# Router logits in two passes of 16 columns, the output's bias product apart, and new orders in five queues

## The chip, the cores and the metric

The kernel runs on one NeuronCore of a Trainium2 chip (trn2). The metric is the device time of one execution in microseconds; its median over the runs is compared. TensorE (PE) multiplies matrices, PEld loads its stationary operands, VectorE (DVE), ScalarE (ACT) and GpSimd (POOL) work on elements, and SyncE (SP) issues DMAs. Each engine takes its instructions strictly in the order in which they are written, and waits between engines are waits on counting semaphores.

## The reference, cut to what matters

The input is `x` of 16 batches, 512 rows and 128 features, float32. Per batch:

```
n   = layernorm(x)
q,k,v = split(n @ w_qkv.T + b_qkv);  q = silu(q);  k = softmax(k over rows)
o   = layernorm(q @ (k.T @ v per head)) * ln_g + ln_b
y   = (o * sigmoid(gate(n))) @ w_out.T + b_out          # the output product and its bias
x1  = x + layernorm(y)
xf  = layernorm(x1)                                     # "features"
logits = rmsnorm(xf) @ router_w.T                       # 8 experts
top 2 experts per row; each expert takes at most 1280 rows, in row order
routed = weighted sum of the two experts' silu(xf @ rg) * (xf @ ru) @ rd
shared = silu(xf @ sg) * (xf @ su) @ sd                 # 1024 hidden features
out = x1 + layernorm(shared + routed)
```

## The kernel before

There are two stages, each a block in which every engine has a queue of its own, ending in a barrier. The change is in the first stage alone. It walks over the 16 batches (a batch is four tiles of 128 rows) and does attention, router, the placing of rows in experts' slots (scatters by indirect DMA from GpSimd) and the shared expert for half of the batches. The second stage does the routed experts, the other half of the shared expert, and the output. It begins by loading the first expert's rows from `slot_x`, which needs every scatter of the first stage.

Float32 products that must be exact to more than one pass gives are made of single-pass products of operands split in a high and a low part (`_hi`, `_lo`, type `fp32r`): `product` makes three passes of 512 columns (low weights times high rows, high times low, high times high). The shared expert's 1024 hidden features are eight chunks of 128. A pair of batches shares one turn of the eight chunks, four in each of its two steps: `gate(m, c)` and `up(m, c)` on TensorE, `silu` on ScalarE, `hidden` on VectorE, `high` (the copy to `h_hi`) on ScalarE, `low` on VectorE (on GpSimd for every fourth chunk), and `down` on TensorE. `gate`, `up` and the running sum of `down` have one PSUM bank each.

The router's logits are made in `logits` as three passes into the same 8 rows of the bank `kg_ps` (`wr_lo` times high, `wr_hi` times low, `wr_hi` times high), copied out by ScalarE (`logits_turned`), transposed back by four TensorE transposes (`logits_in_rows`) and copied to `lg` by VectorE (`logits_in`). The bank `kg_ps` serves the keys, the gate of attention and the logits, one after the other. `turn_ps` serves the transposed rows, the transposed features and the ranks; `small_ps` the transposed exponentials, the key-value products, the transposed outputs and the shared expert's rows; `oy_ps` the attention output and the output product. In `projected` the bias (`pick` times `bo_parts`, one pass of 512 columns) opens the sum, and eight float32 half passes of the output product follow.

The order is written out by hand: `step(h, i, q)` of each engine lists what the engine does in step `i`, and `live(lag)` says that a thing is done for batch `i - lag`. So in one step several batches are in hand: `live(-1)` the keys of the next batch, `live(0)` attention of this one, `live(2)` the router of the one two steps back, and chunks `(2, c)` and `(3, c)` of the shared expert. Steps -2 to 3 and 14 to 19 are written out, those between are a loop over pairs of steps. With a batch number known while building, a function checks each buffer (`ready`); in the loop only the waits that are not implied by another stand.

Functions of the steps that are spoken of below: `turn_features`, `weighted_x`, `key_values`, `gating`, `turn_exp`, `turn_output`, `shared_rows`, `ranks` on TensorE; `exponent` (the exponential of the keys, written to `ek_t`, with its sum), `exp_in` (the copy `ek`), `silu_of_q`, `squares_of_y` on ScalarE; `key_max`, `key_bias`, `gated_output` (writes `u`) on VectorE; `power_...` (a power of -0.5), `scatter`, `low` and `low_shared` on GpSimd. ScalarE has one activation table at a time: the exponential and Silu each bring an ACT_TABLE_LOAD in each step.

## Time and profile before

| | |
|---|---|
| median of 3 runs | 697.59 us (694.45 to 699.68) |
| profiled execution | 696.02 us |
| its span | 694.1 us |
| busy in the span | PE 91%, DVE 79%, ACT 69%, POOL 60% |
| mean granted TensorE clock | 0.969 of full speed |

The span goes from the first to the last instruction of the profiled execution, and the rest of its time lies around it. Busy shares are means over two stages with different limits, and TensorE's busy time counts pipelined matmuls to their modelled ends, so that small waits between them don't show in it.

### The profile page before, as it was taken

Reading aid. Unit: us, or ns where it says so; the run is one execution under the profiler, and the core shown is the slowest. Engines: PE = TensorE matmul, PEld = TensorE weight load, DVE = VectorE, ACT = ScalarE, POOL = GpSimd, SP = SyncE. Lnnn points to the kernel's source line nnn. Section 1 sums busy time; section 2 is a strip of 40 time slices with the busy share of each in tenths; the row PEclk is TensorE's granted clock in tenths of the full one; section 3 lists DMA queues with packets and bytes.
Section 4 is the critical chain, followed back from the end, with each engine's and each line's share of the span. In section 5 each row is a group of like instructions: output and inputs, shape, how many; then the busy total and the mean of one; then the engine's idle time right before and its main releaser. Section 6 shows DMA issues by size and latency. Waiting matters only on the chain.

```text
span 694.1 us, 14017 instructions
## 1 busy us (share of the span) xinstructions
PE 633.3 (91%) x3268; PEld 494.4 (71%) x3268; DVE 546.5 (79%) x1885; ACT 479.4 (69%) x1175; POOL 415.8 (60%) x378
## 2 busy tenths in 40 slices
PE   3679999999999999988399999999999899999990
PEld 1456777777777777755288888888888677777760
DVE  4659998888898988896167787778776499999993
ACT  2878888888888888753266676667666466666661
POOL 3427887777777778888315666766766533333331
PEclk9989999999999999999699999999999999999996
DMA  6812212222226000000122322332210222222221
GB/s 183 343 47 93 66 65 74 73 72 76 72 73 226 10 7 9 9 6 4 43 74 90 97 78 90 106 97 80 83 46 27 87 77 91 91 91 91 91 92 45
DMA packets 29909, 55.16 MB, mean 79 GB/s; under 512 B 6380, under 2 KB 13564, under 8 KB 29868
## 3 DMA queue, kind: packets, MB, share of 16 engines
q1 hardware_dynamic: 23212, 44.13, 19.3%
q0 software_dynamic: 6656, 10.57, 4.4%
q8 instruction: 16, 0.26, 0.2%
q14 instruction: 25, 0.20, 0.1%
HBM read 26.17 MB, written 31.78 MB: 83 GB/s over the span
## 4 chain that ended last, share of the span: by engine, by line
PE 37%; DVE 4%; issue 4%; ACT 2%; POOL 2%; DVEq 1%; DMA 0%; POOLq 0%; ACTq 0%
PE bank L1946 8%; PE bank L1947 8%; PE bank L1948 8%; PE bank L2013 3%; PE bank L2015 3%; PE bank L2014 3%; DVE z L1861 2%; PE bank L1941 1%; PE bank L1981 1%; DVE hid L1832 1%; ACT t_squares L1655 1%; POOL routed_y L1396 1%; DVE z L1851 1%; ACT y_t L1629 1%; PE bank L2042 0%
## 5 line engine op out<-in xcount | busy, mean ns | idle before, releaser
L414 POOL DMA_INDIRECT slot_x<-a_wide,a_slot_now x128 | 130.4, 1019 | 37.5 <-issue 37.0
L1396 POOL DMA_INDIRECT routed_y<-y_rows,dest x80 | 90.6, 1132 | 22.5 <-issue 17.9
L1576 ACT ACTIVATE gated<-bank 128x512 f32<-128x512 f32 (+1 forms) x96 | 50.6, 528 | 60.0 <-PE bank L1948 58.2
L1760 DVE TENSOR_TENSOR hid<-gated,bank 128x512 f32<-128x512 f32 (+1 forms) x96 | 57.2, 596 | 40.4 <-PE bank L1948 30.6
L1946 PE MATMUL bank<-xf_hi,xf_lo 128*128 128x512 f32 (+1 forms) x192 | 71.2, 371 | 1.4 <-DVE xf_lo L1751 1.4
L1693 POOL TENSOR_TENSOR h_lo<-hid,h_hi 128x512 fp32r<-128x512 f32 (+1 forms) x32 | 32.6, 1019 | 66.4 <-ACT h_hi L1583 63.3
L1720 POOL TENSOR_TENSOR h_lo<-hid,h_hi 128x512 fp32r<-128x512 f32 x24 | 33.6, 1399 | 63.3 <-ACT h_hi L1629 63.2
L1947 PE MATMUL bank<-xf_lo,xf_hi 128*128 128x512 f32 (+1 forms) x192 | 68.9, 359 | 0.0
L1948 PE MATMUL bank<-xf_hi 128*128 128x512 f32 (+1 forms) x192 | 68.9, 359 | 0.0
L1636 ACT ACTIVATE gated<-bank 128x512 f32<-128x512 f32 x64 | 38.0, 594 | 38.0 <-PE bank L2015 37.8
L1111 PE MATMUL bank<-xf_hi,s_lo 128*128 (+1 forms) x128 | 58.2, 455 | 4.1 <-DVE a_wide L1000 2.8
L1583 ACT ACTIVATE h_hi<-hid 128x512 fp32r<-128x512 f32 (+1 forms) x96 | 53.1, 553 | 4.8 <-DVE hid L1760 4.6
L1832 DVE TENSOR_TENSOR hid<-gated,bank 128x512 f32<-128x512 f32 x64 | 43.1, 680 | 16.2 <-POOL h_lo L1720 9.4
L2013 PE MATMUL bank<-xf_hi,s_lo 128*128 (+1 forms) x128 | 51.3, 401 | 0.2 <-DVE hid L1832 0.2
L1113 PE MATMUL bank<-xf_hi,s_hi 128*128 (+1 forms) x128 | 51.3, 401 | 0.0
L1112 PE MATMUL bank<-xf_lo,s_hi 128*128 (+1 forms) x128 | 51.0, 398 | 0.0
L2015 PE MATMUL bank<-xf_hi,s_hi 128*128 (+1 forms) x128 | 50.6, 396 | 0.0
L2014 PE MATMUL bank<-xf_lo,s_hi 128*128 (+1 forms) x128 | 50.6, 396 | 0.0
L1000 DVE TENSOR_TENSOR a_wide<-a_wide,bank 128x512 f32<-128x512 f32 x64 | 43.9, 685 | 8.4 <-POOL a_h_lo L404 3.2
L1629 ACT ACTIVATE h_hi<-hid 128x512 fp32r<-128x512 f32 x64 | 40.0, 625 | 13.9 <-DVE hid L1832 13.6
L553 ACT ACTIVATE a_wide<-bank 128x512 f32<-128x512 f32 x64 | 39.0, 610 | 12.7 <-DVE a_wide L1000 9.2
L461 ACT ACTIVATE a_scratch<-bank 128x128 f32<-128x128 f32 x128 | 33.9, 289 | 16.2 <-PE bank L1235 16.2
(212 smaller groups left out, 1963.5 us busy)
## 6 DMA issues: line engine op xcount, KB each, us to landing
routed_y<-shared SPq DMA_DIRECT2D x16, 512.0 KB, 3.8
routed<-routed_y SPq DMA_DIRECT2D x16, 512.0 KB, 3.4
slot_x<-a_wide SPq DMA_DIRECT2D x10, 524.0 KB, 6.2
xg<-slot_x SPq DMA_DIRECT2D x16, 262.0 KB, 2.7
res<-x SPq DMA_DIRECT2D x16, 256.0 KB, 3.0
out<-fin SPq DMA_DIRECT2D x16, 256.0 KB, 2.0
slot_x<-a_wide,a_slot_now POOLq DMA_INDIRECT x128
raw<-rg SPq DMA_DIRECT2D x8, 256.0 KB
```

The costliest lines, as they stand in the source:

```text
L414: g.indirect_dma_start(out=slot_x, out_offset=bass.IndirectOffsetOnAxis(ap=slot_now[q][:, c:c + 1], axis=0), in_=row_of(xf[q], c % J), in_ ...
L1111: mm(dst, s_lo[:, wa:wa + P], a_hi, start=start, stop=False)
L1113: return mm(dst, s_hi[:, wa:wa + P], a_hi, start=False, stop=stop)
L1396: g.indirect_dma_start(out=routed_y, out_offset=bass.IndirectOffsetOnAxis(ap=dest[k][:, j:j + 1], axis=0), in_=y_rows[k % 2][:, j * H:(j + ...
L1583: nc.scalar.activation(h_hi[c % RING][:, 0:n], hid[c % 2][:, 0:n], ACT.Copy).then_inc(R["r_hhi"], 1)
L1760: v.tensor_tensor(hid[c % 2][:, 0:n], gated[c % 2][:, 0:n], up_ps[c % 2][:, 0:n], ALU.mult).then_inc(R["r_hid"], 1)
L1946: mm(dst, w_lo[q][:, wa:wa + P], a_hi, start=start, stop=False)
L1947: mm(dst, w_hi[q][:, wa:wa + P], a_lo, start=False, stop=False)
L1948: return mm(dst, w_hi[q][:, wa:wa + P], a_hi, start=False, stop=stop)
L2013: mm(dst, s_lo[:, wa:wa + P], a_hi, start=start, stop=False)
L2014: mm(dst, s_hi[:, wa:wa + P], a_lo, start=False, stop=False)
L2015: return mm(dst, s_hi[:, wa:wa + P], a_hi, start=False, stop=stop)
```

## The change

The split router weights lie side by side in one tile of 16 columns (`wr_parts`: 8 high, 8 low). The first pass multiplies all 16 with the high rows, and the second the 8 high columns with the low rows, into the first 8 of the 16 PSUM rows. The 16 rows are copied out and transposed back, and VectorE adds the two groups of 8 while it reads them (a reduction in place of a copy). The output's bias product is a function of its own, `output_bias`, and is issued earlier than the output product. Setup work counts its semaphores in another way (`setup_dve`, `sd_done`). The order of the steps is new on TensorE, VectorE, ScalarE and GpSimd, and some waits in the loop go to other places.

```diff
-                    mm(kg_ps[0:E, :], wr_lo[:, :], hi, start=True, stop=False)
-                    mm(kg_ps[0:E, :], wr_hi[:, :], lo, start=False, stop=False)
-                    mm(kg_ps[0:E, :], wr_hi[:, :], hi, start=False, stop=True).then_inc(S["lgt_ps"], 1)
+                    mm(kg_ps[0:2 * E, :], wr_parts[:, :], hi, start=True, stop=False, skip_group_check=True)
+                    mm(kg_ps[0:E, :], wr_parts[:, 0:E], lo, start=False, stop=True,
+                       skip_group_check=True).then_inc(S["lgt_ps"], 1)
...
-                    copy(lgt[:, :], kg_ps[0:E, :]).then_inc(S["lgt"], 1)
+                    copy(lgt[:, :], kg_ps[0:2 * E, :]).then_inc(S["lgt"], 1)
...
-                        o = nc.tensor.transpose(kg_ps[:, j * E:(j + 1) * E], lgt[:, j * P:(j + 1) * P],
-                                                ident[0:E, 0:E])
+                        o = nc.tensor.transpose(kg_ps[:, j * 2 * E:(j + 1) * 2 * E], lgt[:, j * P:(j + 1) * P],
+                                                ident[0:2 * E, 0:2 * E])
...
-                    v.tensor_copy(lg[:, :], kg_ps[:, 0:J * E]).then_inc(S["lg"], 1)
+                    both = kg_ps[:, 0:2 * J * E].rearrange("p (j s e) -> p j s e", s=2, e=E)
+                    v.tensor_reduce(je(lg[:, :]), both.rearrange("p j s e -> p j e s"), AX.X,
+                                    ALU.add).then_inc(S["lg"], 1)
...
-                def projected(b):
-                    ready(pe, "u", b + 1)
+                def output_bias(b):
...
                     mm(oy_ps[:, :], pick[:, :], bo_parts[:, :].rearrange("p (o h) -> p o h", o=1)
                        .broadcast_to([LO + 1, J, H]), start=True, stop=False, skip_group_check=True)
+
+                def projected(b):
+                    ready(pe, "u", b + 1)
                     for j in range(J):
...
                 def gating(b):
-                    if isinstance(b, int):
-                        ready(pe, "exp", b + 1)
+                    ready(pe, "exp", b + 1)
+                    if isinstance(b, int):
...
-                sp.wait_ge(S["setup_dve"], 10)
+                sp.wait_ge(S["setup_dve"], 11)
```

The new steps in full order, in the diff's names (`(lag)` is the batch's distance, `(lag, c)` a chunk; first-time setup work is left out but for `low_shared`, `high_shared` and `centre_sd`):

```
TensorE: turn_features(2) weighted_x(0) gate(3,3) up(3,3) key_values(0) down(3,0) logits(2)
         gate(2,0) up(2,0) turn_xn(-1) logits_in_rows(2) attended(0) shared_rows(4, odd steps)
         keys(-1) gate(2,1) down(3,1) down(3,2) up(2,1) ranks(2) queries(-1) turn_output(0)
         gating(-1) gate(2,2) output_bias(0) down(3,3) up(2,2) turn_exp(-1) projected(0)
   before: down(3,0) gate(2,0) logits(2) up(2,0) turn_xn(-1) shared_rows(4) logits_in_rows(2)
         attended(0) keys(-1) gate(2,1) up(2,1) down(3,1) gate(2,2) ranks(2) queries(-1)
         turn_output(0) down(3,2) up(2,2) down(3,3) turn_exp(-1) projected(0, with its bias)
         turn_features(1) weighted_x(-1) gating(-1) key_values(-1) gate(2,3) up(2,3)
ScalarE: shared_out(4) squares_of_y(1) [high_shared(0)] features_high(2) gate_tanh(0) silu(3,3)
         normalise_x(-1) high(3,2) [high_shared(1), (2)] logits_turned(2) silu(2,0) high(3,3)
         weight_tanh(4) turned_xn(-1) squares_of_out(0) shared_in(4) silu(2,1) exponent(-1)
         high(2,0) affine_out(0) silu(2,2) silu_of_q(-1) high(2,1) exp_in(-1)
   before: silu_of_q(0) features_high(2) squares_of_y(1) high(3,2) gate_tanh(0) silu(3,3)
         normalise_x(-1) silu(2,0) logits_turned(2) high(3,3) turned_xn(-1) squares_of_out(0)
         high(2,0) silu(2,1) shared_in(4) exponent(-1) weight_tanh(3) affine_out(0) silu(2,2)
         shared_out(3) exp_in(-1) high(2,1)
GpSimd:  scatter(3: 6,7) low(3,3) power_out(0) [low_shared(0)] power_res(1) power_x(-2)
         scatter(2: 0) [low_shared(1), (2)] scatter(2: 1,2,3) power_y(0) scatter(2: 4,5)
   before: power_res(1) power_x(-2) scatter(2: 0,1,2,3) [low_shared(1)] power_y(0) scatter(2: 4,5)
         [low_shared(2)] scatter(2: 6) low(2,3) scatter(2: 7) power_out(-1) [low_shared(0)]
VectorE: gated_output(1) squared_scale(2) features(2) shift_of_x(-1) low(3,0) stats_of_x(-2)
         mean_square(2) hidden(3,2) low(3,1) variance_of_y(1) [centre_sd] weighted_x_in(0)
         features_low(2) one_over_sum(0) moments_of_x(-2) kv_scaled(0) hidden(3,3) kv_in_heads(0)
         add_residual(1) kv_centred(0) low(3,2) logits_in(2) stats_of_res(1) variance_of_x(-2)
         top_of(2) hidden(2,0) top_experts(2) variance_of_row(2) variance_of_out(0) key_max(-1)
         experts_in_rows(2) moments_of_res(1) one_hot(2) key_bias(-1) variance_of_res(1)
         logit_distance(3) chosen_experts(2) normalise_out(0) places_of(2) pick_places(2)
         weights_of(4) distance(2) slots_of(2) hidden(2,1)
```

VectorE's order before stands in its `step` above.

## Rows read from the trace of the kernel before

**Rows 1.** The page: its first line, and one group (busy us, mean ns).
```profile
span 694.1 us, 14017 instructions
...
L1000 DVE TENSOR_TENSOR a_wide<-a_wide,bank 128x512 f32<-128x512 f32 x64 | 43.9, 685 | 8.4 <-POOL a_h_lo L404 3.2
```

**Rows 2.** Table of windows: the first and the last of twelve.
```profile
core 0: us, PE busy (x) PEld busy (x) DVE busy (x) ACT busy (x) POOL busy (x), PEclk, DMA share, GB/s
...
71.00:88.00 17.00, 17.00 (x95) 12.61 (x95) 15.70 (x79) 14.53 (x39) 14.54 (x14) 1.00 0.24 76
...
258.00:275.00 17.00, 17.00 (x98) 12.88 (x97) 14.21 (x67) 15.07 (x38) 13.44 (x14) 1.00 0.04 10
```

**Rows 3.** Timeline of TensorE, two steps (start us, us, engine, line, operation).
```profile
148.33 0.19 PE L1310 MATMUL bank<-a_takenb,a_onesb 128*128 128x32 bf16 x1
...
159.21 0.39 PE L1284 MATMUL bank<-xf_hi,a_wr_lo 128*8 x1
...
159.44 0.40 PE L1285 MATMUL bank<-xf_lo,a_wr_hi 128*8 x1
...
161.14 0.41 PE L1297 MATMUL bank<-ident,a_lgt 8*128 8x8 f32 x4
...
167.65 0.48 PE L1111 MATMUL bank<-a_h_hi,s_lo 128*128 128x512 f32 x1
...
172.22 1.06 PE L1213 MATMUL bank<-a_ek,a_xn 128*128 128x128 f32 x8
...
184.38 0.19 PE L1310 MATMUL bank<-a_takenb,a_onesb 128*128 128x32 bf16 x1
```

**Rows 4.** Timeline of the start: GpSimd, VectorE, TensorE.
```profile
31.31 2.35 POOL L421 TENSOR_TENSOR s_lo<-shared,s_hi 128x1024 fp32r<-128x1024 f32 x1
...
31.38 2.31 DVE L732 SCALAR_TENSOR_TENSOR a_nmr<-a_mv,a_rs 128x4 f32<-128x4 f32 x1 [0.30 <-POOL a_rs L399]
...
42.07 1.64 POOL L399 TENSOR_TENSOR a_rs<-a_ve,mhalf 128x8 f32<-128x8 f32 x1
...
43.80 0.69 DVE L806 SCALAR_TENSOR_TENSOR a_wide<-a_tg,a_wide 128x512 f32<-128x512 f32 x1 [1.89 <-ACT a_wide L506]
...
43.87 1.09 PE L1107 MATMUL bank<-ident,a_ek_t 128*128 128x128 f32 x4 [1.25 <-ACT a_ek_t L471]
```

**Rows 5.** Timeline of the stage's end: TensorE, GpSimd, SyncE's queue.
```profile
318.79 0.19 PE L1310 MATMUL bank<-a_takenb,a_onesb 128*128 128x32 bf16 x1
...
333.02 0.97 POOL L414 DMA_INDIRECT slot_x<-a_wide,a_slot_now  x1 [0.30 <-issue]
...
334.00 1.28 POOL L404 TENSOR_TENSOR a_h_lo<-a_wide,a_h_hi 128x512 fp32r<-128x512 f32 x1
...
335.45 0.99 POOL L414 DMA_INDIRECT slot_x<-a_wide,a_slot_now  x1 [0.17 <-issue]
...
339.67 0.81 SPq L1497 DMA_DIRECT2D xg<-slot_x  x2
```

**Rows 6.** Timeline of VectorE and ScalarE inside steps.
```profile
150.92 1.28 ACT L553 ACT_TABLE_LOAD   x1
...
152.22 0.60 ACT L553 ACTIVATE a_wide<-bank 128x512 f32<-128x512 f32 x1
...
152.71 0.59 ACT L457 ACTIVATE a_ek<-bank 128x512 f32<-128x512 f32 x1
...
153.19 0.63 ACT L457 ACTIVATE a_h_hi<-a_wide 128x512 fp32r<-128x512 f32 x1
...
153.71 0.69 ACT L484 ACTIVATE a_q_t<-bank,a_bqkv 128x512 f32<-128x512 f32 x1
...
161.59 0.19 DVE L892 COPY a_lg<-bank 128x32 f32<-128x32 f32 x1
...
164.88 0.27 DVE L747 TENSOR_SCALAR a_kbias<-a_kmax,a_bqkv 128x1 f32<-128x1 f32 x1
...
165.22 1.28 ACT L471 ACT_TABLE_LOAD   x1 [0.38 <-DVE a_kbias L747]
...
167.10 0.19 ACT L471 ACTIVATION_READ_ACCUMULATOR a_ek_t<-bank,a_kbias 128x1 f32 x1
```

More of the change, by code:

```diff
@@ L425, in step @@
                     live, live_x, first, last_of, chunk = turns(h, i, q)
+                    if live(3):
+                        scatter(i - 3, (q - 3) % 2, (6, 7))
+                        low(*chunk(3, 3))
+                    if live(0):
+                        power_out(i)
+                    if first(0):
+                        low_shared(0)
                     if live(1):
@@ L430, in step @@
                     if live(2):
-                        scatter(i - 2, (q - 2) % 2, (0, 1, 2, 3))
+                        scatter(i - 2, (q - 2) % 2, (0,))
                     if first(0):
                         low_shared(1)
+                    if first(1):
+                        low_shared(2)
+                    if live(2):
+                        scatter(i - 2, (q - 2) % 2, (1, 2, 3))
                     if live(0):
@@ L437, in step @@
                         scatter(i - 2, (q - 2) % 2, (4, 5))
-                    if first(1):
-                        low_shared(2)
-                    if live(2):
-                        scatter(i - 2, (q - 2) % 2, (6,))
-                        low(*chunk(2, 3))
-                        scatter(i - 2, (q - 2) % 2, (7,))
-                    if live(-1):
-                        power_out(i + 1)
-                    if first(-1):
-                        low_shared(0)
                 g.wait_ge(S["ident"], 9)
@@ L531, in normalise_x @@
                 def normalise_x(b):
+                    ready(act, "aT_ps", b)
                     ready(act, "nmr", b + 1)
@@ L622, in step @@
                         output_bias_high()
-                    if live(2):
-                        high(*chunk(2, 0))
-                        silu(*chunk(2, 1))
                     if live(4):
@@ L1021, in step @@
                         gate_weights_in()
+                    if live(3):
+                        low(*chunk(3, 0))
                     if live(-2):
@@ L1038, in step @@
                     if live(3):
-                        low(*chunk(3, 1))
-                        low(*chunk(3, 2))
                         hidden(*chunk(3, 3))
@@ L1322, in step @@
                     live, live_x, first, last_of, chunk = turns(h, i, q)
+                    if live(2):
+                        turn_features(i - 2, (q - 2) % 2)
+                    if live(0):
+                        weighted_x(i)
+                    if live(3):
+                        gate(*chunk(3, 3))
+                        up(*chunk(3, 3))
+                    if live(0):
+                        key_values(i)
                     if live(3):
@@ L1353, in step @@
                         turn_output(i, h + (q - 3) // 2)
+                    if live(-1):
+                        gating(i + 1)
+                    if live(2):
+                        gate(*chunk(2, 2))
+                    if live(0):
+                        output_bias(i)
                     if live(3):
-                        down(*chunk(3, 2))
+                        down(*chunk(3, 3))
                     if live(2):
                         up(*chunk(2, 2))
-                    if live(3):
-                        down(*chunk(3, 3))
                     if live(-1):
@@ L1363, in step @@
                         projected(i)
-                    if live(1):
-                        turn_features(i - 1, (q - 1) % 2)
-                    if live(-1):
-                        weighted_x(i + 1)
-                        gating(i + 1)
-                        key_values(i + 1)
-                    if live(2):
-                        gate(*chunk(2, 3))
-                        up(*chunk(2, 3))
                 pe.wait_ge(S["ident"], 9)
```

168 lines of the change are left out of this document (85 added, 83 removed).

## The prediction

> **What bounds the kernel now.** I read the page first [rows 1]: the span is 694.1 us and the whole execution 696.0 us, so 1.9 us lie around it; the runs' median is 697.59 us, 1.57 us above that execution. Then the table of windows, which finds the stage of the change. It is the stage up to about 340 us: attention for 16 batches, and the shared expert for the first half of them, one batch per step. From 71 to 275 us all twelve windows read a busy TensorE of 17.00 in 17.00 at a granted clock of 1.00, the 2.4 GHz level [rows 2]. Busy can hide small waits, so the timeline settles it: the same instruction (the first matmul of `ranks`) comes at 148.33 and, two steps on, at 184.38 [rows 3], a period of 36.05 us or 18.02 a step, of which every second step carries four extra transposes (`shared_rows`). TensorE sets the pace there, and it has no idle time to give. At both ends the pace is another's. The start waits step by step on chains across engines: TensorE stood idle 1.25 us before the transposes at 43.87 [rows 4]. The end hangs on GpSimd: after its last `low` (334.00 to 335.28) come the last `down`, an eviction, four transposes and the copy, and the next stage's load is issued at 339.67 [rows 5], with TensorE idle most of that time.
>
> **The change part by part.**
>
> *The logits' pass.* Three passes of 512 columns become two. Starts of consecutive passes lie 0.23 us apart (159.21, 159.44) [rows 3], so TensorE's step shrinks by 0.23: over the twelve windows of 17 us (204 us, 11.3 steps; I count 12 with the part to 290 us) that is **-2.8 us** if nothing else is late. That the stationary operand has 16 columns, the eviction 16 partitions and the transposes 16 rows costs nothing that I can find: the eviction keeps its 512 columns, and a copy of 128 partitions by as many takes 0.59 us [rows 6], and the four transposes are one block of 0.41 us already [rows 3]. The sum of the two halves takes the place of a copy on VectorE, one small instruction for another; I put it at nothing, hidden by VectorE's spare 2 us a window (15 busy of 17) [rows 2], and at 0.1 us a step without that cover.
>
> *The bias product on its own.* It stays one pass. Where it stood, between float32 transposes and the float32 output product, it broke a run of single-pass products; now it stands inside one, but `key_values` now breaks another. Four runs before, four after: zero, between -0.1 and +0.1 a step.
>
> *The orders.* Most of the list is a rotation: `turn_features`, `weighted_x`, `gate`/`up` of chunk 3, the gated output and the last two scatters cross the step's border, with the same neighbours. Semaphore counts change (SyncE waits for 11 in place of 10 long before the load is used), and some waits turn from peeled steps into the loop; none of those is late. Two moves matter, because TensorE has queued work behind them.
>
> First, `gating(i+1)`, which overwrites the bank that the exponential reads, is now ahead of `gate` chunk 2 where it stood behind `weighted_x`. From the logits' transposes to the end of `turn_output`, TensorE has the same blocks in both orders, four triple products among them: 161.14 to 167.65, 6.51 us [rows 3]. The chain beside it: the transposes take 0.41, `lg` starts at 161.59, the key bias ends at 165.15, the exponential's accumulator at 167.29 [rows 6], which is 3.56 and 2.14 us. The new order puts one `hidden` (0.69 on the mean [rows 1], some 0.6 from start to start, since neighbours overlap by 0.1) and one small instruction into the first part: 0.45 + 3.56 + 0.68 + 2.14 = 6.83. So `gating` would come 0.3 us too early in steps without `shared_rows`; with them (four transposes more, 0.4 us by those of the logits) it is on time. The 3.56 holds waits of the old order, some 0.2. Stall: 0.05 to 0.15 a step on the mean. Behind it in TensorE's queue stands everything else.
>
> Second, the activation table for Silu is loaded only when the wait of `silu` chunk 2 is over: the exponential's own load, at 165.22, began right behind the key bias, after 0.38 us of waiting for it [rows 6]. With `gate` chunk 2 so late, that wait ends late, and behind it in ScalarE's queue stand `silu_of_q`, `high` and the copy `ek`, for which `weighted_x` waits. Chain: the product 0.95 (two spacings, one full pass, and the late start behind float32 work), table 1.30 (150.92 to 152.22), Silu 0.49, `high` 0.52, `silu_of_q` 0.57 (0.69 less an overlap of 0.12), `ek` 0.59 [rows 6], hops of 0.07: 4.49 us. TensorE in that time: `gate`, bias, `down`, `up`, `turn_exp`, output product, `turn_features`; the old order's stretch from 167.65 to 172.22 has the same work, 4.57, less up to 0.19 because the bias no longer breaks a run [rows 3]: 4.38. Stall 0.1 a step, between 0 and 0.2.
>
> Together 0.15 to 0.35, of which I take 0.12, near the low end: both are differences of sums of 4 to 7 us known to about 0.15, and both sums include start-up that overlaps. Steady state: 12 x (-0.23 + 0.12) = **-1.3 us**, bounds -2.8 (no stall) and +1.4 (0.35).
>
> *Table price.* A table load and what follows take 1.30 us in this trace [rows 6]. The Trainium skill, page "ScalarE: Activation LUTs", section "What ACT_TABLE_LOAD costs", gives some 1283 ns for the load and as much again, about 1380 ns, for a drain, 2.66 us for every switch of sets. By the trace's 1.30 the stall is the 0.1 above; by the page's figure it would be about 1.5 a step, which is a rival below. The trace speaks against it: the next activation starts 1.30 us after the load does.
>
> *The start.* `gating(2)` can now fill the gap of 1.25 us in front of 43.87 [rows 4], because it needs the exponential alone and not the eviction that the transposes wait for: -0.8 us, once. Against it, `low_shared(2)` moves ahead of `power_y(1)` on GpSimd, right behind the power that ends at 43.71, while VectorE's gated output starts at 43.80 [rows 4]. What such a meeting costs is to be seen at 31.31: a like `low_shared` of 2.35 us held a VectorE instruction of four columns for 2.31 us. If GpSimd is first, the gated output is late by up to 2.3 and the gain is gone. Half of each: **-0.4 us**, bounds -2.0 (a second early step gains as well) and +1.0.
>
> *The end.* GpSimd's last three items were scatter 6, `low`, scatter 7; now both scatters come first. `low` is late by one scatter with its gap, 0.99 + 0.3 [rows 5], and the last `down`, eviction, transposes and copy follow it with nothing beside them: **+1.3 us**, bounds 0 and +1.5. (Before that GpSimd has the same work in both orders.)
>
> Sum on the profiled execution: -1.3 - 0.4 + 1.3 = -0.4 us, 695.6; on the median 697.59 - 0.4 = **697.2 us**.
>
> **The rivals.**
> *Faster*: both chains have more slack than I read, VectorE wins the meeting, and the end costs nothing: -2.8 - 2.0 = -4.8, 692.8 us. For it: a start-to-start difference counts pipelined starts as work. Against it: the end's three instructions can be read off.
> *Slower, by the table load behind `gate` chunk 2*: the stall passes 0.23 a step, from where the saved pass no longer pays. At 0.5 (0.3 and 0.2, my upper ends of the two chains with a meeting of GpSimd's and VectorE's instructions) the steps give 12 x (0.5 - 0.23) = +3.2, with the end +4.5: 702.1 us. For it: the two chains are already longer than TensorE's stretch by my sums. Against it: a stall once taken moves TensorE's later blocks as well, and gives VectorE and ScalarE time.
> *The pass doesn't matter*: GpSimd closes the step instead. It is busy 14.54 of 17 in the first of the steady windows [rows 2], each of eight scatters has an idle gap of 0.3, which comes to 17 or a little under. Then the step stays 18.0, and the start and the end remain: 697.59 - 0.4 + 1.3 = 698.5 us.
> *A table switch costs a drain too*: 12 x (1.5 - 0.23) = +15.2, with start and end +16.1: 713.7 us. The page named above is its only support.
>
> **How the numbers follow.** Forecast 0.50, faster 0.21, slower by the stall 0.15, pass without effect 0.12, drain 0.02. A change under 1% (7 us) can't be told from none here: the three runs before span 5.2 us. Only the far tails of "faster" and of "slower" pass that line: faster by over 1% 0.08, slower by over 1% 0.06 (the drain's 0.02 in it), within 1% 0.86. The range goes from the faster rival less the spread of a median (about 1.8) to the slower one: 691 to 702 us; what is left out is the drain and half of the tails.
>
> **What would show it.** Right: the first matmul of `ranks` comes every 35.7 to 36.0 us in two steps; the logits have two passes; TensorE shows short idle times in front of `gating` released by the exponential, and in front of `weighted_x` released by `ek`; a load is issued some 1.3 us later after the last `ranks` than before (20.9 us, 318.79 to 339.67 [rows 5]). Wrong: a period of 35.6 with no such idle time (then the stalls were mine alone), or over 36.1; a last `low` that ends before GpSimd's last scatter would have ended; a start shorter or longer by over 2 us, which the time of the second `ranks` shows. The forecast fails most easily by the ends, where every chain is reordered and where I followed only the links named here.

## The result and the profile after

The changed kernel takes 700.49 us (median of 22 runs, 698.07 to 703.30) against 697.71 us for the kernel before on the same chips (22 runs, 693.08 to 702.06): a ratio of 1.0043, 95% interval 1.0023 to 1.0064. It is slower by some 3 us where I had forecast a change of -0.4. The profiled execution of after is 702.88 us long.

The first line of its page and the table of windows answer [rows 1, 2].

```profile
span 700.8 us, 14025 instructions
```

```profile
core 0: us, PE busy (x) PEld busy (x) DVE busy (x) ACT busy (x) POOL busy (x), PEclk, DMA share, GB/s
71.00:88.00 17.00, 15.84 (x91) 11.62 (x90) 15.16 (x70) 13.05 (x34) 12.41 (x12) 1.00 0.22 75
88.00:105.00 17.00, 16.72 (x94) 12.13 (x93) 15.89 (x79) 14.41 (x39) 13.80 (x13) 1.00 0.24 75
...
258.00:275.00 17.00, 17.00 (x96) 12.63 (x95) 14.35 (x66) 15.18 (x38) 13.75 (x13) 1.00 0.03 8
```

TensorE's clock is still granted in full, but the engine is no longer busy from end to end of these windows. The timeline of TensorE shows the period (it answers [rows 3]):

```profile
151.93 0.19 PE L1316 MATMUL bank<-a_takenb,a_onesb 128*128 128x32 bf16 x1
...
162.32 0.40 PE L1290 MATMUL bank<-xf_hi,a_wr_parts 128*16 x1
162.55 0.40 PE L1291 MATMUL bank<-xf_lo,a_wr_parts 128*8 x1
...
164.70 0.42 PE L1303 MATMUL bank<-ident,a_lgt 16*128 16x16 f32 x4
...
169.47 0.39 PE L1116 MATMUL bank<-xf_hi,s_hi 128*128 x1
169.95 0.19 PE L1316 MATMUL bank<-a_takenb,a_onesb 128*128 128x32 bf16 x1
...
171.11 0.60 PE L1110 MATMUL bank<-ident,a_wide 128*128 128x128 f32 x4
171.87 1.13 PE L1194 MATMUL bank<-a_xn_t,a_wg 128*128 128x512 f32 x2 [0.17 <-ACT a_ek_t L471]
...
188.38 0.19 PE L1316 MATMUL bank<-a_takenb,a_onesb 128*128 128x32 bf16 x1
```

The logits have two passes, 0.23 us from start to start. Yet `ranks` comes at 151.93 and 188.38: two steps take 36.45 us, not 36.05, and not the 35.59 that one pass less a step would give. From the logits' transposes to `gating` it is 7.17 us where TensorE's own work is 6.51 [rows 3]. The time is lost in front of `ranks` (169.95, 0.25 later than the spacing of passes asks for) and of `gating` (171.87), which waits for the exponential. Only 0.17 of it is listed as a wait, because a matmul's end is modelled: the starts have to be read. No wait of TensorE for `ek` is listed between 85 and 285 us.

VectorE and GpSimd in the same step show why the exponential is late; `lg` starts at 165.16 and the key bias ends at 169.67, 4.51 us, where it was 3.56 before [rows 6]:

```profile
165.16 0.22 DVE L894 TENSOR_REDUCE a_lg<-bank 128x32 f32<-128x64 f32 x1 [0.35 <-PE bank L1303]
...
167.56 0.71 DVE L886 TENSOR_SCALAR a_ve<-a_ms 128x4 f32<-128x4 f32 x1
168.20 0.15 DVE L791 TENSOR_SCALAR a_ve_o<-a_ssq_o 128x4 f32<-128x4 f32 x1
168.27 0.68 DVE L742 TENSOR_REDUCE a_kmax<-bank 128x1 f32<-128x512 f32 x1
...
169.41 0.26 DVE L748 TENSOR_SCALAR a_kbias<-a_kmax,a_bqkv 128x1 f32<-128x1 f32 x1
```

```profile
166.94 1.30 POOL L403 TENSOR_TENSOR a_h_lo<-a_wide,a_h_hi 128x512 fp32r<-128x512 f32 x1
```

`variance_of_row` (L886) works on four columns, as does the line below it, which takes 0.15. It takes 0.71 and ends at 168.27, right behind GpSimd's `low` (to 168.24). The view of that one line says that it is so in every step (from 85 to 285 us; the three times are the shortest, the median and the longest, in ns):

```profile
L886 DVE TENSOR_SCALAR a_ve<-a_ms x11: 705/718/765, 94.6 to 276.9; 128x4 f32<-128x4 f32 x11
```

ScalarE follows (it answers [rows 6]): the exponential's table load begins behind the key bias, Silu's (173.02) right behind `affine_out`, while `gate` chunk 2 is still running (its last pass ends at 173.69).

```profile
169.75 1.28 ACT L471 ACT_TABLE_LOAD   x1 [1.34 <-DVE a_kbias L748]
171.04 0.69 ACT L471 ACTIVATE a_ek_t<-bank,a_kbias 128x512 f32<-128x512 f32 x1
...
172.24 0.77 ACT L506 ACTIVATE a_wide<-bank,a_lnb,a_lng 128x512 f32<-128x512 f32 x1
173.02 1.28 ACT L553 ACT_TABLE_LOAD   x1
```

```profile
173.30 0.39 PE L1116 MATMUL bank<-xf_hi,s_hi 128*128 x1
```

At the start (it answers [rows 4]) `low_shared(2)` does meet the gated output of batch 1, which takes 2.79 us, and the output product waits for it:

```profile
46.51 2.35 POOL L420 TENSOR_TENSOR s_lo<-shared,s_hi 128x1024 fp32r<-128x1024 f32 x1
```

```profile
46.62 2.79 DVE L807 SCALAR_TENSOR_TENSOR a_wide<-a_tg,a_wide 128x512 f32<-128x512 f32 x1 [2.16 <-ACT a_wide L506]
```

```profile
49.46 0.71 PE L1265 MATMUL bank<-a_wo_c,a_wide 128*128 128x128 f32 x4 [1.35 <-DVE a_wide L807]
```

At the end (it answers [rows 5]; GpSimd, then SyncE's queue, whose row is the next stage's load) the last `low` stands behind both scatters:

```profile
331.44 1.03 POOL L413 DMA_INDIRECT slot_x<-a_wide,a_slot_now  x1 [0.19 <-issue]
...
340.44 0.97 POOL L413 DMA_INDIRECT slot_x<-a_wide,a_slot_now  x1 [0.30 <-issue]
341.43 1.28 POOL L403 TENSOR_TENSOR a_h_lo<-a_wide,a_h_hi 128x512 fp32r<-128x512 f32 x1
```

```profile
347.10 0.81 SPq L1507 DMA_DIRECT2D xg<-slot_x  x2
```

Where the 6.7 us between the two profiled spans went can be read from three marks, `attended` of batches 4 and 14 (TensorE's product with `kvm`) and the last `ranks`: start to `attended(4)` +2.73 (89.37 to 92.10), ten steps +2.03, from `attended(14)` to the last `ranks` +2.89, from there to the next stage's load -0.22, the second stage -0.73. The medians differ by 2.8 us only, so one profile's start can't be taken at its word; more on this below. Between these two profiles the end (2.89 - 0.22 = +2.67) cost more than the ten steps.

### The profile page after: what moved, and what is told of

It is laid out like the page before. It is cut to its first block, busy times and chain, and to the rows that moved or that the text cites. A ratio compares the mean times of both kernels' runs of the same rounds, so it can differ in the third digit from the quotient of the medians.

```text
span 700.8 us, 14025 instructions
## 1 busy us (share of the span) xinstructions
PE 635.1 (91%) x3252; PEld 491.4 (70%) x3252; DVE 556.2 (79%) x1885; ACT 476.4 (68%) x1175; POOL 418.0 (60%) x378
## 4 chain that ended last, share of the span: by engine, by line
PE 29%; DVE 8%; issue 6%; ACT 3%; DVEq 2%; POOL 2%; DMA 0%; POOLq 0%; ACTq 0%
PE bank L1956 8%; PE bank L1958 8%; PE bank L1957 8%; DVE z L1871 2%; DVE hid L1842 2%; DVE fin L1885 2%; PE bank L1951 1%; DVE z L1861 1%; PE bank L1991 1%; ACT t_squares L1665 1%; POOL routed_y L1406 1%; DVE h_lo L1850 1%; PE bank L2023 1%; PE bank L2025 1%; PE bank L2024 1%
## 5 line engine op out<-in xcount | busy, mean ns | idle before, releaser
L413 POOL DMA_INDIRECT slot_x<-a_wide,a_slot_now x128 | 134.4, 1050 | 40.9 <-issue 40.9
L1114 PE MATMUL bank<-xf_hi,s_lo 128*128 (+1 forms) x128 | 63.7, 497 | 1.7 <-DVE a_wide L1003 1.7
L2023 PE MATMUL bank<-xf_hi,s_lo 128*128 (+1 forms) x128 | 51.4, 401 | 0.2 <-DVE hid L1842 0.2
```

The lines of the kernel that those rows point to most:

```text
L413: g.indirect_dma_start(out=slot_x, out_offset=bass.IndirectOffsetOnAxis(ap=slot_now[q][:, c:c + 1], axis=0), in_=row_of(xf[q], c % J), in_ ...
L1114: mm(dst, s_lo[:, wa:wa + P], a_hi, start=start, stop=False)
L2023: mm(dst, s_lo[:, wa:wa + P], a_hi, start=start, stop=False)
```

## The experiments

Each line of the table is one profiled run; the first two lines are the kernels before and after. "Two steps" is the time between the sixth and the eighth `ranks` (in before 148.33 to 184.38); "drain" goes from `attended(14)` to the last `ranks`, "tail" from there to the load. The ratio is to the kernel before, run in the same set, with its 95% interval. The rows come from five sets, in which the kernel before has medians of 696.02 to 697.79 us, so kernels of different sets are compared by their ratios.

| kernel | to attended(4) | two steps | drain | tail | median us | ratio |
|---|---|---|---|---|---|---|
| before | 89.37 | 36.05 | 49.15 | 20.88 | 697.71 | 1 |
| after | 92.10 | 36.45 | 52.04 | 20.66 | 700.49 | 1.0043 (1.0023 to 1.0064) |
| key_max_first | 89.58 | 35.64 | 51.28 | 21.22 | 696.34 | 0.9992 (0.9967 to 1.0017) |
| row_behind_key_bias | 89.67 | 36.32 | 52.48 | 20.74 | 699.22 | 1.0035 (1.0013 to 1.0058) |
| two_passes_alone | 94.47 | 35.59 | 48.76 | 21.13 | 695.58 | 0.9981 (0.9949 to 1.0014) |
| three_passes_new_orders | 89.13 | 39.41 | 52.45 | 20.26 | 715.68 | 1.0274 (1.0242 to 1.0306) |
| gating_back | 94.86 | 37.56 | 51.43 | 21.24 | 710.64 | 1.0199 (1.0155 to 1.0242) |
| low_shared_back | 89.01 | 36.44 | 51.71 | 21.21 | 699.59 | 1.0038 (1.0010 to 1.0066) |
| low_on_vector | 88.32 | 35.64 | 49.17 | 17.54 | 689.07 | 0.9889 (0.9845 to 0.9933) |
| before_low_on_vector | 94.93 | 36.17 | 49.57 | 18.30 | 694.44 | 0.9963 (0.9932 to 0.9994) |
| two_passes_low_on_vector | 87.96 | 35.73 | 48.97 | 18.27 | 689.64 | 0.9891 (0.9839 to 0.9944) |
| three_passes_low_on_vector | 88.63 | 36.12 | 49.23 | 17.54 | 692.16 | 0.9915 (0.9882 to 0.9948) |
| low_on_vector_shared_back | 87.82 | 35.63 | 48.81 | 17.51 | 688.39 | 0.9869 (0.9816 to 0.9922) |
| last_low_between | 90.16 | 36.43 | 51.73 | 19.88 | 698.72 | 1.0027 (1.0000 to 1.0055) |

### The meeting taken off the chain, and moved to another instruction

Two changes of VectorE's order in the changed kernel. First, `key_max` goes ahead of the two small instructions:

```diff
                         top_experts(i - 2)
-                        variance_of_row(i - 2)
-                    if live(0):
-                        variance_of_out(i)
                     if live(-1):
                         key_max(i + 1)
+                    if live(2):
+                        variance_of_row(i - 2)
+                    if live(0):
+                        variance_of_out(i)
```

> The changed kernel with key_max ahead of variance_of_row and variance_of_out on VectorE. Theory (GpSimd's low holds variance_of_row for some 0.55 us, and this lies on the chain to the key bias, the exponential and the early gating): the key bias ends some 0.7 us earlier after the logits' reduction (3.8 in place of 4.5), TensorE's idle time ahead of gating goes, and two steps take 35.6 to 35.8 us in place of 36.45; some 4 us less than the changed kernel, about 696 to 697. Rival (the chain is too long for the early gating even without the meeting): two steps take 36.2 us or more and the time stays within 1 us of the changed kernel's.

Second, `variance_of_row` alone goes away, behind the key bias:

```diff
                         top_experts(i - 2)
-                        variance_of_row(i - 2)
...
                         key_bias(i + 1)
+                    if live(2):
+                        variance_of_row(i - 2)
```

> The changed kernel with variance_of_row alone behind key_bias. Theory (any small copy-like instruction of VectorE that comes while low runs is held until low ends): now variance_of_out, next in the queue, is held for 0.6 to 0.7 us instead, key_max is as late as before less 0.1, two steps take 36.2 to 36.45 us and the time stays within 1 us of the changed kernel's. Rival (it is variance_of_row that is slow, by its own operands or wait): two steps take 35.6 to 35.8 us, some 4 us less.

With `key_max` first two steps take 35.64 us and the kernel 696.34. GpSimd's `low` ran from 162.77 to 164.07 in the step shown here (VectorE's rows), `key_max` started in the middle of it and was not held, and the key bias ended at 164.93, 3.94 us after the start of `lg`:

```profile
160.99 0.22 DVE L894 TENSOR_REDUCE a_lg<-bank 128x32 f32<-128x64 f32 x1 [0.35 <-PE bank L1304]
...
163.39 0.67 DVE L742 TENSOR_REDUCE a_kmax<-bank 128x1 f32<-128x512 f32 x1
163.98 0.16 DVE L886 TENSOR_SCALAR a_ve<-a_ms 128x4 f32<-128x4 f32 x1
...
164.66 0.27 DVE L748 TENSOR_SCALAR a_kbias<-a_kmax,a_bqkv 128x1 f32<-128x1 f32 x1
```

With `variance_of_row` moved alone, `variance_of_out` is held in its place, by the same amount, to the end of `low` (164.16 to 165.48), and two steps take 36.32:

```profile
164.79 0.73 DVE L791 TENSOR_SCALAR a_ve_o<-a_ssq_o 128x4 f32<-128x4 f32 x1
165.44 0.68 DVE L742 TENSOR_REDUCE a_kmax<-bank 128x1 f32<-128x512 f32 x1
```

Both theories' numbers held or nearly so (the key bias came at 3.94 us where 3.8 was expected), and the rivals fell: it is neither `variance_of_row` by itself nor the early `gating` by itself, but whichever of the two small instructions runs beside `low` ahead of the key's maximum.

### What the pass is worth, in either order

The kernel before with only the logits in two passes (the tile of 16 columns, 16 rows copied out and transposed, the sum on VectorE):

```diff
-                    mm(kg_ps[0:E, :], wr_lo[:, :], hi, start=True, stop=False)
-                    mm(kg_ps[0:E, :], wr_hi[:, :], lo, start=False, stop=False)
-                    mm(kg_ps[0:E, :], wr_hi[:, :], hi, start=False, stop=True).then_inc(S["lgt_ps"], 1)
+                    mm(kg_ps[0:2 * E, :], wr_parts[:, :], hi, start=True, stop=False, skip_group_check=True)
+                    mm(kg_ps[0:E, :], wr_parts[:, 0:E], lo, start=False, stop=True,
+                       skip_group_check=True).then_inc(S["lgt_ps"], 1)
```

> The kernel before with the logits in two passes of 16 columns, and nothing else of the change (old orders, bias inside the output product). Theory (the pass is worth its spacing, and the loss is the orders'): two steps take 35.58 us in place of 36.05, and the time is 2.5 to 3.5 us less than the kernel before, a ratio of 0.995 to 0.996. Rival (GpSimd or another engine closes the step): two steps take 36.0 and the time is that of the kernel before.

In the steps the theory held to the hundredth (152.75 to 188.34, 35.59 us):

```profile
152.75 0.19 PE L1312 MATMUL bank<-a_takenb,a_onesb 128*128 128x32 bf16 x1
...
188.34 0.19 PE L1312 MATMUL bank<-a_takenb,a_onesb 128*128 128x32 bf16 x1
```

The time did not follow: 695.58 us, a ratio whose interval holds both 1 and the 0.996 that was expected. This profile's start is 5.1 us longer than before's, though the order there is the same.

The changed kernel with three passes again (rows, widths and VectorE's copy as before the change):

```diff
-                    mm(kg_ps[0:2 * E, :], wr_parts[:, :], hi, start=True, stop=False, skip_group_check=True)
-                    mm(kg_ps[0:E, :], wr_parts[:, 0:E], lo, start=False, stop=True,
-                       skip_group_check=True).then_inc(S["lgt_ps"], 1)
+                    mm(kg_ps[0:E, :], wr_parts[:, E:2 * E], hi, start=True, stop=False)
+                    mm(kg_ps[0:E, :], wr_parts[:, 0:E], lo, start=False, stop=False)
+                    mm(kg_ps[0:E, :], wr_parts[:, 0:E], hi, start=False, stop=True).then_inc(S["lgt_ps"], 1)
```

> The changed kernel with the logits again in three passes into 8 rows (new orders, bias apart). Theory (the logits lie ahead of the chain from their transposes to gating, so their pass is not hidden by it): two steps take 36.9 us in place of 36.45, and the time is 2.5 to 3.5 us more than the changed kernel's, about 703. Rival (the chains across engines set the step, and the pass is hidden by them): two steps take 36.45 and the time is that of the changed kernel.

Neither: 715.68 us, two steps 39.41. The meeting had fallen on another instruction. In this step the last scatter on GpSimd and `low` follow each other without a gap, and VectorE's `variance_of_x` (four columns) waits through the end of the one and all of the other:

```profile
188.35 0.97 POOL L413 DMA_INDIRECT slot_x<-a_wide,a_slot_now  x1 [0.30 <-issue]
189.34 1.30 POOL L403 TENSOR_TENSOR a_h_lo<-a_wide,a_h_hi 128x512 fp32r<-128x512 f32 x1
```

```profile
188.71 1.97 DVE L724 TENSOR_SCALAR a_ve<-a_mv 128x4 f32<-128x4 f32 x1
```

Eleven steps in a row show 1.96 to 1.98 us. The key's maximum, the experts and the mask all stand behind it. A pass of 0.23 us more moved the two engines against each other by so little, and the time that VectorE is held went from 0.55 to 1.8 us a step.

### Gating where it was

```diff
                         weighted_x(i)
+                        gating(i)
...
-                    if live(-1):
-                        gating(i + 1)
                     if live(2):
                         gate(*chunk(2, 2))
```

> The changed kernel with gating back behind weighted_x, as before the change; the rest of the new orders stays, and with it the meeting of GpSimd's low and variance_of_row. Theory (the meeting costs because TensorE waits for the exponential in front of the early gating): that idle time goes, only ranks still waits some 0.2 us for the mask, two steps take 35.7 to 36.0 us in place of 36.45, and the time is 2.5 to 4 us less than the changed kernel's. Rival (the late key bias reaches TensorE by turn_exp, ek and weighted_x as well, or the logits now wait for the gate's tanh): two steps take 36.2 us or more.

The rival's way came true, and dearer than it said: 710.64 us, two steps 37.56. The kernel doesn't test the place of `gating` alone, since the meeting moved as well. `low` now met `variance_of_x` in every step (0.92 and 1.25 us in turn), so the key bias was late again, and it reaches TensorE without `gating` too. In this order ScalarE runs from the exponential's table load (193.84) without a gap over two loads, the exponential, `high`, `affine_out`, `silu`, `silu_of_q` and `high` to the end of `ek` (200.60), 6.76 us, and `weighted_x` waits for it:

```profile
189.64 1.25 DVE L724 TENSOR_SCALAR a_ve<-a_mv 128x4 f32<-128x4 f32 x1
```

```profile
200.65 1.16 PE L1216 MATMUL bank<-a_ek,a_xn 128*128 128x128 f32 x8 [0.36 <-ACT a_ek L457]
```

TensorE's listed waits from 85 to 285 us are 3.9 us for `ek` and 2.2 for the mask, some 0.57 a step; the period is 0.99 a step above TensorE's own 17.79 (35.59 / 2). Where the rest of it stands I did not trace.

### Low_shared(2) back behind power_y(1)

```diff
-                    if first(1):
-                        low_shared(2)
                     if live(2):
                         scatter(i - 2, (q - 2) % 2, (1, 2, 3))
                     if live(0):
                         power_y(i)
+                    if first(1):
+                        low_shared(2)
```

> The changed kernel with GpSimd's low_shared(2) back behind power_y(1). Theory (at the start low_shared(2) holds the gated output of batch 1): the gated output takes 0.7 us in place of 2.8, the output product of batch 1 comes 1 to 1.4 us earlier, two steps still take 36.45 us, and the time is 1 to 1.5 us less than the changed kernel's. Rival (the start is set by TensorE's low clock and other waits that take up what is won): the output product is earlier, and attended of batch 4 and the time are the same within 1 us.

The gated output of batch 1 is not held any more (VectorE):

```profile
45.23 0.69 DVE L807 SCALAR_TENSOR_TENSOR a_wide<-a_tg,a_wide 128x512 f32<-128x512 f32 x1 [2.17 <-ACT a_wide L506]
```

`attended(4)` comes at 89.01, and the ratio is 1.0038 where after's is 1.0043: the rival held in the time, and a gain is not shown. Nor does the hold set the start in the other kernels. Where the gated output of batch 1 takes 2.78 or 2.79 us, `attended(4)` comes at 92.10 (after), 89.67, 89.13, 88.32, 88.63, 90.16 and 94.86 (`gating_back`). In `key_max_first` the gated output started 0.20 ahead of `low_shared(2)` and took 0.69, and `attended(4)` came at 89.58.

### Every fourth low on VectorE

The changed kernel with no `low` on GpSimd at all. It does the same work on another engine; VectorE gets 0.68 us a step more.

```diff
-            POOL_LOWS = (3,)
+            POOL_LOWS = ()
...
                         scatter(i - 3, (q - 3) % 2, (6, 7))
-                        low(*chunk(3, 3))
...
+                    if live(3):
+                        low(*chunk(3, 3))
                     if live(4):
                         weights_of(i - 4)
```

> The changed kernel with every fourth low on VectorE (ahead of weights_of) in place of GpSimd. Theory (GpSimd's low is what holds VectorE's small instructions, in the steps, at the end, and it is itself the last of the end): two steps take 35.6 to 35.8 us, from attended of batch 14 to the last ranks the time falls from 52.0 to 50 us or less, from there to the next stage's load from 20.7 to some 18 us; 6 to 9 us less than the changed kernel, some 692 to 694. Rival (VectorE, busy some 15.3 of 17 us, has no room for 0.68 us more): two steps take 36.2 us or more, and only the end gains, 1 to 3 us.

689.07 us, 1.1% less than the kernel before and 3 us under the expected range; the theory's marks held: two steps 35.64, drain 49.17, tail 17.54. Against after these are 12 x 0.405 = 4.9 us in the steps, 2.9 in the drain and 3.1 in the tail, 10.9 together, and the ratios differ by as much (0.0154 of 697 us, 10.7): the expected total was less than its own marks. VectorE is busy 15.97 and 14.92 of 17 us in the first and the last of the steady windows, so it has the room. TensorE is busy throughout again:

```profile
71.00:88.00 17.00, 17.00 (x96) 12.59 (x94) 15.97 (x79) 14.42 (x39) 12.48 (x12) 1.00 0.20 69
258.00:275.00 17.00, 17.00 (x98) 12.70 (x98) 14.92 (x73) 14.72 (x40) 13.00 (x13) 1.00 0.04 10
```

At the end GpSimd's last instruction is a scatter, and the load follows it in 3.0 us:

```profile
329.20 0.97 POOL L413 DMA_INDIRECT slot_x<-a_wide,a_slot_now  x1 [0.30 <-issue]
```

```profile
333.19 0.81 SPq L1508 DMA_DIRECT2D xg<-slot_x  x2
```

Four kernels tell the gains apart. The same move in the kernel before (there ahead of `hidden` of chunk (2,1)):

```diff
-            POOL_LOWS = (3,)
+            POOL_LOWS = ()
...
-                        scatter(i - 2, (q - 2) % 2, (6,))
-                        low(*chunk(2, 3))
-                        scatter(i - 2, (q - 2) % 2, (7,))
+                        scatter(i - 2, (q - 2) % 2, (6, 7))
...
+                    if live(3):
+                        low(*chunk(3, 3))
                     if live(2):
                         hidden(*chunk(2, 1))
```

> The kernel before with every fourth low on VectorE (ahead of hidden of chunk (2,1)) in place of GpSimd; nothing of the change. Theory (in the old orders low holds nothing on a chain that TensorE waits for in the steps, so that only the end gains): two steps take 36.0 to 36.1 us as before; the end gains 3 to 4 us, most of it between the last ranks and the next stage's load (17.5 to 18 us in place of 20.9); about 693 to 694. Rival (the meetings cost the old orders as well): two steps take less than 36.0 us.

The same with the logits in two passes as well:

> The kernel before with the logits in two passes and every fourth low on VectorE; old orders. Theory (TensorE sets the step, and both gains add): two steps take 35.6 us, the end gains 3 to 4 us, about 690 to 691, level with the new orders with low on VectorE (689). Rival (the start gives the pass's gain back, as it seemed in the two passes alone): two steps take 35.6 us but the time is 692.5 us or more.

The changed kernel with this move and three passes:

> The changed kernel with the logits in three passes and every fourth low on VectorE. Theory (the 39.4 us for two steps of the three passes in the new orders were the meeting of low and variance_of_x alone, and without it the pass costs TensorE 0.23 us a step): two steps take 36.1 to 36.2 us and the time is 2.5 to 3.5 us above the two passes with low on VectorE (689), some 692. Rival (a third pass makes another chain of the new orders too long): two steps take 37 us or more.

And the changed kernel with this move and `low_shared(2)` behind `power_y(1)`, both by the diffs above:

> The changed kernel with every fourth low on VectorE and low_shared(2) back behind power_y(1). Theory (at the start TensorE's clock and other waits take up what the earlier gated output wins): the gated output of batch 1 is not held, two steps take 35.65 us, and the time is within 1 us of the same kernel without this (689). Rival: 1 to 1.5 us less, 688 or under.

In their steps all four came as their theories said, or near it. The old orders take 36.17 us for two steps, 0.1 us more than expected (`low` now stands on VectorE ahead of `hidden` and `normalise_out`; that this is the reason is not shown). They gain 2.6 us in the tail and lose 0.4 in the drain, 2.2 where 3 to 4 were expected of the end (2.8 with the two passes as well); the median, 694.44, is 3.4 us under that of before (697.79 in this set). The two passes on top of it bring 35.73 and 689.64 us. Three passes in the new orders take 36.12, not 39.41: with the meeting gone a pass costs 0.24 us a step, and the ratio rises from 0.9889 to 0.9915, 1.8 us where 2.5 to 3.5 were expected; the two intervals overlap, so in the time this pass is not shown. Old and new orders are level once `low` is on VectorE (689.64 and 689.07). The lowest is the last, 688.39 us, ratio 0.9869 (0.9816 to 0.9922), faster than both kernels. Its lead over the one without the second move is 0.7 us by the medians and 1.4 by the ratios, whose intervals overlap: theory and rival are not told apart.

### The very last low between the last two scatters

```diff
-                        scatter(i - 3, (q - 3) % 2, (6, 7))
-                        low(*chunk(3, 3))
+                        if isinstance(i, int) and i == B + 2:
+                            scatter(i - 3, (q - 3) % 2, (6,))
+                            low(*chunk(3, 3))
+                            scatter(i - 3, (q - 3) % 2, (7,))
+                        else:
+                            scatter(i - 3, (q - 3) % 2, (6, 7))
+                            low(*chunk(3, 3))
```

> The changed kernel with GpSimd's very last low (batch 15) between the last two scatters, as before the change; every other step unchanged. Theory (step of the prediction on the end: the order of low and the two scatters is worth one scatter with its gap): the last low starts 1.27 us earlier after the last ranks (13.7 in place of 15.0 us), the next stage's load 1.0 to 1.3 us earlier (19.4 to 19.7 after the last ranks in place of 20.66), the rest as in the changed kernel, some 1 us less, about 699.5. Rival (the load waits for the last scatter in any order): 20.4 us or more from the last ranks to the load, and no gain.

From the first scatter of batch 15 to the end of `low` it is 10.02 us (329.66 to 339.68) where it was 11.27 in after (331.44 to 342.71): 1.25, the price of the order. The tail shrank by 0.78 only, from 20.66 to 19.88, because the first scatter came 5.55 us after the last `ranks` here and 5.00 there. The ratio is 1.0027 against after's 1.0043, with intervals that overlap. So the size expected for the tail was missed, between theory and rival, while the term behind it held.

## Why the prediction was wrong

*The saved pass* was right: 0.23 us a step, shown in the old orders (36.05 to 35.59) and in the new (36.12 to 35.64). Its columns, eviction, transposes and sum cost nothing that a period shows. In the whole time it is not shown: the two passes alone have a ratio whose interval holds 1.

*The first chain is the step that failed.* I compared 6.83 us of chain with 6.51 of TensorE's work and took, for both chains together, a stall of 0.12 us a step, which lies below the range of 0.15 to 0.35 that I gave with it (its parts add up to 0.05 to 0.35). Measured are 18.22 - 17.79 = 0.43, so that twelve steps cost 12 x (0.43 - 0.23) = +2.4 us where the sum had -1.3. The sum of the chain left out that VectorE's instructions can be held by GpSimd's. I had priced such a meeting at the start, at 31.31 [rows 4], and put one into the slower rival, without looking for the instructions that run beside `low` in the new order; it was the first thing to ask, since the change moves `low` and `variance_of_row` both. What I had summed to 4.24 us from `lg` to the key bias (3.56 + 0.68) takes 3.94 in the same order without a `low` on GpSimd (159.69 to 163.63 in `low_on_vector`) and 4.51 with it. Without the meeting the stall is 0.02 to 0.03 (35.64 against 35.59), so the chains alone were shorter than my sums, as the faster rival said.

*The second chain* did not exist as I described it, and cost nothing here: `ek` ended at 176.79 and `weighted_x` started at 177.32. Silu's table load does not wait for the `gate` product: it began at 173.02, right behind `affine_out`, and the product ended at 173.69. I had carried over what the exponential's load does (it does follow the key bias, in after too). The chain of ScalarE behind it is real, though: in the kernel with `gating` moved back it is 6.76 us long and TensorE waits for its end.

*The drain of a table switch*, my last rival, is out: the activation after a load starts 1.29 us after the load (169.75 to 171.04). The Trainium skill, page "ScalarE: Activation LUTs", section "What ACT_TABLE_LOAD costs", has about 1.38 us more per switch; this trace does not agree.

*The start* stays open in its sum. Of the two effects that I set against each other, the dear one came: `low_shared(2)` held the gated output by 2.1 us. The +2.7 us of this pair of profiles lies outside my bounds (-2.0 to +1.0). But how much of it reaches the median can't be told: with one and the same order at the start, `attended(4)` came at 89.37, 94.47, 94.93 and 87.96 us in four kernels of the old orders, whose first steps differ in a pass or a `low` only, and between 88.32 and 92.10 in seven of the new, which differ as little. The old orders' profiles part early, on TensorE. In before and in the two passes alone the transposes of batch 0's exponentials start at 16.68 and 16.69. The eight products of `weighted_x` behind them then take 1.16 us in the one and 2.07 in the other (before, then the two passes alone):

```profile
18.03 1.16 PE L1213 MATMUL bank<-a_ek,a_xn 128*128 128x128 f32 x8 [0.69 <-ACT a_ek L457]
```

```profile
18.49 2.07 PE L1215 MATMUL bank<-a_ek,a_xn 128*128 128x128 f32 x8 [0.69 <-ACT a_ek L456]
```

The granted clock reads 1.00 there in both, so its record doesn't show the cause. Between 30 and 60 us it differs (1.00, 0.66 and 1.00 in the three windows of 10 us of before; 0.66, 0.79 and 0.70 in the two passes alone; 1.00 is 2.4 GHz, and what lies under it are means with stretches at 1.2). What decides that clock was not tried. Such starts may also be why the profiles of before and after lie 6.7 us apart and the medians 2.8; that is not shown.

*The end* was right in its one term and wrong as a sum: +1.3 forecast, +2.67 measured in drain and tail. The order of `low` and the scatters costs 1.25 us, as taken (1.3). I wrote that GpSimd has the same work in both orders ahead of that, and stopped there. But the drain took 2.9 us more. In it the last scatter of batch 14 and the `low` behind it met `one_hot`, ahead of the mask for which `ranks(14)` waits (VectorE, then GpSimd):

```profile
311.58 1.98 DVE L935 TENSOR_TENSOR a_oh<-a_expert_id,a_wide 128x32 bf16<-128x32 f32 x2
```

```profile
311.13 0.97 POOL L413 DMA_INDIRECT slot_x<-a_wide,a_slot_now  x1 [0.30 <-issue]
312.12 1.28 POOL L403 TENSOR_TENSOR a_h_lo<-a_wide,a_h_hi 128x512 fp32r<-128x512 f32 x1
```

From `ranks(13)` to `ranks(14)` it is 16.82 us here, 14.90 before and 14.55 with `low` on VectorE. In each of the seven kernels with new orders and `low` on GpSimd `one_hot` takes 1.96 to 2.00 us there, and in none of the other seven; before had a meeting of its own in the drain, the copy of `experts_in_rows`, 1.19 us in place of 0.16. The tail itself came out 0.2 shorter, not 1.3 longer, because the batch's first scatter followed the last `ranks` 1.07 us sooner (5.00 against 6.07), and from there to the end of the last `low` it took only 0.85 more than before (11.27 against 10.42), since one scatter of before took 1.41 in place of 0.97.

Of my signs, two of those for "wrong" came: a period over 36.1 (36.45), and a start longer by over 2 us (the second `ranks` at 78.79 where it was at 76.02). Of those for "right" there were the two passes and the idle time in front of `gating`, but no wait for `ek`, and no later load after the last `ranks`.

Of the rivals, "slower by the stall" named the right kind of cause, a meeting of GpSimd's and VectorE's instructions, and nearly the price (0.5 a step against 0.43), the latter by luck: 0.2 of its 0.5 was the second chain. "The pass doesn't matter" is out: GpSimd never closed the step.

## What to carry to other kernels

When an order is rewritten, list for each wide GpSimd instruction over SBUF (128x512 and 128x1024 here), and for the scatter ahead of it, which VectorE instructions will run beside it, and keep small ones off the chain there. What such a meeting costs depends on the phase of two queues: a pass of 0.23 us more took it from 0.55 to 1.8 us a step here. If VectorE has some 1 us of 17 to spare, the GpSimd instruction may be better off on VectorE: 0.68 us a step there took some 11 us off the changed kernel's 700 here. Read a stage's steady period and its two ends as separate terms, each with its own mark, since one profile's start differed by 5 us here with the same order in it.

## What the runs showed of the hardware

*A wide GpSimd tensor instruction holds some VectorE instructions and not others.* Held to the end of `low` (128x512) were TENSOR_SCALAR of 128x4 within SBUF (0.70 to 0.77 us in after's steps instead of 0.15; 0.90 to 1.26 with `gating` moved back). With a scatter ahead of `low`, TENSOR_SCALAR took 1.97 and a pair of TENSOR_TENSOR with two SBUF operands 1.98 in place of 0.25. Not held were the TENSOR_REDUCE of `key_max` from PSUM (0.67, started inside `low`) and the FIND_INDEX8 of the experts (0.16 each beside `low`). The Trainium skill, page "SBUF — State Buffer", section "Who interferes with whom", says that VectorE and GpSimd share a pair of ports under an exclusive lock, that tensor_scalar can contend for it and a tensor_tensor with both inputs in SBUF does, and that a reduction never does on trn2. Beside `low` the traces agree in the first two; the reduction they show reads PSUM, so a reduction over SBUF beside `low` is not tested.

*GpSimd's powers hold nothing.* They are TENSOR_TENSOR over SBUF too, of 128x4 or 128x8, and take 1.0 to 1.9 us. Well inside them (from 0.1 us behind their start to 0.3 ahead of their end) TENSOR_SCALAR of 128x4 within SBUF took 0.15 to 0.17 us in all fourteen traces, and the TENSOR_TENSOR that writes `placed` (two SBUF operands, 128x32) 0.18 to 0.19. In after (GpSimd, then VectorE):

```profile
170.80 1.64 POOL L398 TENSOR_TENSOR a_rs<-a_ve,mhalf 128x8 f32<-128x8 f32 x1
```

```profile
171.32 0.17 DVE L991 TENSOR_SCALAR wts<-a_tw 128x4 f32 x1
```

What tells them from `low` was not tried.

*A scatter holds VectorE in its later part, and hands over to `low` without letting it in.* In the kernel before, `variance_of_x` took 0.15 where it started 0.39 to 0.48 us into a scatter of 0.99, and `variance_of_out`, starting 0.66 to 0.75 into one, was held to the scatter's end (0.24 to 0.32). In the three passes of the new orders `variance_of_x` began 0.36 us after the scatter had, was held over the scatter's remaining 0.61, and over the whole of `low`, which came 0.02 us behind the scatter: 1.97 us for four columns, in eleven steps alike. Why the scatter held it from 0.36 on there, and not from 0.39 on in before, stays open.
